# First attention: order of the output product's matmuls, pair by pair over four token tiles

### What does this kernel compute?

```python
att = jax.nn.softmax(att, axis=-1)
y = jnp.einsum('bhqk,bkhd->bqhd', att, v)
y = y.reshape(Bx, Tx, HD)
return y @ w_out                       # (512 x 1024) @ (1024 x 128) for each batch
...
x = x + _L0_attn_ref(_layernorm(x, axis=-1), ...)
```

### What was edited?

The two loops of `output` are exchanged: the pair is outside, the token tile inside. The wait before each matmul now asks for the division of just that pair and tile, and the bank is summed as one group.

```diff
             def output(s, b, rows):
                 s.work.wait_free(pe, b, "out")
                 bank = work[s.work.bank("out")]
-                for i in range(TILES):
-
-                    pe.wait_ge(s.rows.sem, s.rows.at(b, s.rows.per - TILES + i + 1))
-                    for k, (y, w) in enumerate(rows):
+                for k, (y, w) in enumerate(rows):
+                    for i in range(TILES):
+
+                        pe.wait_ge(s.rows.sem, s.rows.at(b, TILES * k + i + 1))
                         last = pe.matmul(bank[:, i * C:(i + 1) * C], y[:, i * P:(i + 1) * P], w,
-                                         start=k == 0, stop=k == len(rows) - 1)
+                                         start=k == 0 and i == 0, stop=k == len(rows) - 1 and i == TILES - 1,
+                                         skip_group_check=True)
                 last.then_inc(s.work.ready.sem, 1)
```

### What did one profiled run look like?

The page is one execution under the profiler, slowest core; times in us unless marked ns, Lnnn a source line. Parts: engine busy times, 40 slices in busy tenths (PEclk is TensorE's granted clock), DMA queues, the critical chain, the costliest instruction groups (busy, mean ns, idle before and its releaser), DMA issues.

```text
span 1130.8 us, 20110 instructions
## 1 busy us (share of the span) xinstructions
PE 956.8 (85%) x6316; PEld 641.7 (57%) x6348; DVE 861.3 (76%) x2224; ACT 585.9 (52%) x1042; POOL 565.7 (50%) x958
## 2 busy tenths in 40 slices
PE   6899999999999989987888888762993778888888
PEld 3477777777677767765444545332881434444535
DVE  4879977998799968997798989843114799897953
ACT  3467745774677545762445445442540345555551
POOL 2188727873787467872434343214706644453330
PEclk9999999999999989998998988855995899999999
DMA  5000000000000000623303032003312531313101
GB/s 152 1 2 1 1 1 1 0 0 0 1 0 0 0 20 14 123 64 112 101 23 100 22 101 69 1 10 30 73 43 57 122 91 33 101 36 95 35 1 38
DMA packets 60048, 47.41 MB, mean 42 GB/s; under 512 B 14292, under 2 KB 56376, under 8 KB 59960
## 3 DMA queue, kind: packets, MB, share of 16 engines
q1 hardware_dynamic: 57272, 41.81, 13.9%
q0 software_dynamic: 2688, 4.54, 2.6%
HBM read 33.11 MB, written 12.58 MB: 40 GB/s over the span
## 4 chain that ended last, share of the span: by engine, by line
PE 54%; DVE 27%; issue 7%; POOL 4%; ACT 3%; DMA 3%; SPq 2%; another core or an unknown queue 0%; DVEq 0%; ACTq 0%; POOLq 0%
PE work L971 9%; PE scores L1009 8%; PE values L1031 8%; PE work L980 6%; DVE MX L1826 6%; PE values L1045 5%; PE work L1158 3%; PE scores L1005 3%; PE values L1381 3%; PE scores L1010 2%; DVE QS L1850 2%; DVE sums L1873 2%; DVE MX L1822 2%; DVE stats L1776 1%; DMA KS<-k_pieces 1%
## 5 line engine op out<-in xcount | busy, mean ns | idle before, releaser
L1561 ACT ACTIVATE PS<-scores 128x512 f32<-128x512 f32 x320 | 186.4, 599 | 184.0 <-PE scores L1005 181.9
L855 POOL TENSOR_SCALAR_AFFINE_SELECT PS<-PS 128x256 f32<-128x256 f32 (+1 forms) x320 | 117.5, 375 | 223.5 <-ACT PS L1561 221.7
L847 POOL TENSOR_TENSOR PL<-full,PH 128x512 fp32r<-128x512 f32 x160 | 205.8, 1286 | 29.3 <-POOL full L835 29.1
L1826 DVE TENSOR_REDUCE MX<-work 128x1 f32<-128x512 f32 (+2 forms) x384 | 176.9, 502 | 35.9 <-PE work L982 35.3
L980 PE MATMUL work<-KS,QS 72*128 72x512 bf16 (+3 forms) x512 | 140.9, 315 | 18.1 <-DMA KS<-k_pieces 8.9
L1536 ACT ACTIVATE full<-scores 128x512 f32<-128x512 f32 x160 | 95.4, 597 | 113.1 <-PE scores L1010 79.2
L1005 PE MATMUL scores<-QS,KS 108*128 108x384 bf16 (+3 forms) x512 | 130.0, 317 | 21.9 <-DVE QS L1850 11.3
L1818 DVE CUSTOM_DVE_ANT_0 work<-work,causal 128x128 f32<-128x128 f32 (+3 forms) x256 | 119.8, 500 | 27.0 <-PE work L980 25.2
L835 POOL TENSOR_SCALAR_AFFINE_SELECT PH<-PH 128x256 fp32r<-128x256 f32 (+1 forms) x160 | 60.1, 376 | 139.2 <-ACT PH L1537 138.9
L1873 DVE RECIPROCAL sums<-sums 128x128 f32<-128x128 f32 x128 | 120.5, 942 | 0.0
L1045 PE MATMUL values<-PS,VS 128*32 128x512 f32 (+3 forms) x1024 | 97.3, 483 | 8.6 <-POOL PS L855 8.5
(11 more groups left out here) (221 smaller groups left out, 2082.3 us busy)
## 6 DMA issues: line engine op xcount, KB each, us to landing
QS<-q_pieces SPq DMA_DIRECT2D x93, 96.0 KB
KS<-k_pieces SPq DMA_DIRECT2D x93, 96.0 KB
k_pieces<-piece SPq DMA_DIRECT2D x40, 128.0 KB, 2.4
q_pieces<-piece SPq DMA_DIRECT2D x24, 128.0 KB, 2.4
W<-in_w SPq DMA_DIRECT2D x1, 2048.0 KB, 8.1
exp_out<-sums SPq DMA_DIRECT2D x8, 256.0 KB, 2.3
rows_home<-yT SPq DMA_DIRECT2D x4, 256.0 KB, 2.3
out<-X SPq DMA_DIRECT2D x4, 256.0 KB, 2.3
```

Source lines behind the costliest of these rows:

```text
L847: nc.gpsimd.tensor_tensor(PL[:, n % P_RING, :], full[:, n % FULL_RING, :], PH[:, n % P_RING, :].bitcast(F32), ALU.subtract).then_inc(s.low ...
L855: nc.gpsimd.affine_select(blocks, blocks, [[0, blocks.shape[1]], [1, P]], ALU.is_ge, nought, base=0, channel_multiplier=-1).then_inc(s.cau ...
L1561: nc.scalar.activation(PS[:, n % PS_RING, :], st[n % ST_BANKS][:, :], ACT.Exp, scale=HD_S ** -0.5).then_inc(s.probs.sem, 1)
L1826: last = v.tensor_reduce(MX[:, g % 2, i, h % GROUP:h % GROUP + 1], src[:, c:c + w], AX_X, ALU.max, negate=True)
```

### How fast was the old version?

| what | value |
|---|---|
| median of three runs | 1137.45 us |
| the profiled execution: its own time | 1132.56 us |
| span of its profile | 1130.8 us |
| mean granted TensorE clock | 0.922 of full speed |
| PE busy | 956.8 us (85%) |
| DVE busy | 861.3 us (76%) |
| ACT busy | 585.9 us (52%) |
| POOL busy | 565.7 us (50%) |
| output product (L1158), share of the chain that ended last | 3% |

### What did the forecast say?

It took the unhidden hand-over between PE and DVE at each first-attention batch's end as the bound. Savings of 3 x 4.5 + 5.0 = 18.5 us, less 1 us for waits and collisions, gave 1120 us, range 1114 to 1129.

### Faster or slower?

The edit saved 1.6% of the run time.

The kernel after takes 1120.83 us (median of four runs, 1117.57 to 1122.33) against 1137.25 us before (median of four, 1134.0 to 1143.2). The ratio is 0.9841 with a 95% interval of 0.9811 to 0.9872: faster by 16.4 us (1.4%) by the two medians and by 1.6% by the ratio.

What follows compares the result with a forecast made beforehand.

Steps and rivals of the forecast that it cites:

- the idle time also costs clock: First-attention output product: granted clock fell to 0.57 in it; without the gap full clock throughout, otherwise only 11.2 us saved, 1126 us.
- The size of a matmul at full clock: Output product on PE: 0.2 us a matmul at clock 1.00, so 28 matmuls take 5.6 us.
- wait for the last division in every batch: Loop batches: the last four matmuls end 0.4 us behind the last division, at 158.4 instead of 163.55, 5.1 us saved.
- the work that DVE still had to do: Loop batches: about 1.8 us of DVE's own work after the divisions, so 4.5 us counted for each batch.
- the 5.0: Fourth batch: the last division at 510.72 decides, the product ends at 511.1 instead of 516.06, 5.0 us saved.
- The sum of the local gains: First attention: three loop batches at 4.5 us and the fourth at 5.0 us, together 18.5 us saved.
- The 1 us taken off for waits and late collisions: Whole kernel: 1 us deducted from the 18.5 us saved, which gives 1120 us.
- The strongest way to be slower: PE's queue: 112 added waits at 0.25 us cost 28 us against 18.5 saved, 1147 us; slower had chance 0.02.

### Why was the prediction right?

1120 us was forecast and 1120.83 us measured. The main cause of the gain: PE no longer stands idle before the output product of the first attention. Filling the gap saves its 2.5 us in each of three loop batches and 3.6 us in the fourth, 11.2 us in all. It also keeps the granted clock at 1.00 through the product, which against the first profile of the kernel before saves another 1.7 us in each loop batch (9.04 to 7.31 us) and 1.0 us in the fourth (8.75 to 7.74). With the new order but the old first wait the kernel took 1140.93 us, a ratio of 1.0007 to before (0.9975 to 1.0039); so it is the early start, and nothing else that this interval would show.

- That the idle time also costs clock, and that the clock would stay up without it: right, though not in every execution. In the first profile of the kernel before, the clock fell to 0.50, the 1.2 GHz level, in part of the product, and the product took 9.04 us. With 12 useless matmuls put into the gap and the old order kept, the clock stayed at 1.00 in all three loop batches and the product took 7.41 us. Over eight profiles the clock fell in 10 of 12 loop batches with the gap and in none of 12 without it. The Trainium skill, page "TensorE: Matmul & The Clock Gate", section "HAM oscillation — how this bites in real kernels", tells of a kernel whose TensorE waits between two bursts of matmuls, so that the next burst starts cold, at the lower clock. The trace agrees in part: the second burst did run at the low level, but in the first profile of the kernel before the fall came 0.4 to 1.4 us after it had begun, not at its start.
- The size of a matmul at full clock was the term that came out wrong. I took 0.2 us from 22 records in a window of 2.20 us. A window counts every record that touches it, also those begun before it and those that end behind it, and the records overlap. Start to start the records measure 0.112 us, a matmul 0.223 us, and the product 7.31 us where 6.4 follows from 0.2. The kernel after has the same 22 records in each 2.20 us at that pace. By the section "Wait — 56ns, not 53.3ns?" of the page "TensorE: Matmul & The Clock Gate" of the Trainium skill, a matmul of 128 columns comes every 55.6 ns warm and 106.7 ns cold. By its page "FP8 and Floating Point Precision", section "TensorE Precision Notes", true fp32 takes four passes. Four passes give 222 ns and 427 ns as estimates from those pages, and the trace agrees: 2 x 0.112 and 2 x 0.213 us.
- From that followed a second error: I had PE wait for the last division in every batch, with the product ending at 158.4 us in the first. The product is the longer one there; PE never waited, and it ended at 159.42. From the end of the work ahead of it to the product's end, each loop batch gained 4.4 us (11.56 to 7.15). The forecast had 5.1 and cut that to 4.5 for the work that DVE still had to do. That 4.5 lies so near 4.4 is partly luck, as it was the longer product that took the difference. In the fourth batch the last matmul did wait, for 0.17 us, and 4.8 us came of the 5.0.
- The sum of the local gains was 18.0 us (3 x 4.4 + 4.8) where I had 18.5. The 1 us taken off for waits and late collisions had no row behind it. The waits cost nothing: the fourth batch has 32 waits against constants, the loop batches 32 against register values, and both run at 0.112 us a record, the pace of before. The strongest way to be slower that I named, a hold of PE's queue at each of the 112 added waits, did not show at all; its price of 0.25 us a wait was assumed and stood in no row.
- That the forecast came within 1 us is luck in part: the medians are 16.4 us apart and the ratio makes it 18.1, with an interval of 14.6 to 21.5. In single profiles the parts move by more than the forecast missed. The first attention ended 21.0 us earlier in the first pair of profiles and 17.7 us in the second, where the local gains were 17.4 us, since the kernel before kept its clock in one loop batch and lost more in the fourth.
- What is left open is the part behind the first attention. It took 3.1 to 10.8 us longer after the change than before it, in two pairs of profiles, at a lower mean clock. A kernel whose first attention ended as late as before's also had a long rest (622.4 us), so an earlier end isn't needed to make it long. Whether a few microseconds of it are a real price was not settled.

### What carries over to other kernels?

A short wait of TensorE inside a dependent chain can cost more than its own length: here 2.5 us of idle time cost 1.6 us more in the product behind it, in most executions. Look at the granted clock in the microseconds behind a gap, in more than one profile, and price it with both. Where a sum has many terms and only the last is late, put the late one last for all outputs; the extra waits on semaphores that are already satisfied were free here, between fp32 matmuls of 0.22 us. Take the pace of a stream of short instructions from starts or from a whole group's length, never from a count in a narrow window, in which overlapping records are counted at both ends.

### What did the runs show of the hardware?

- A gap of 2.5 us ahead of the product was followed by low clock in 10 of 12 loop batches over four profiles. In the first profile of the kernel before it came 2.9 to 3.9 us after PE went idle, when PE was already busy again. In the other two batches the same gap left the clock at 1.00 and the product at 7.41 us. Gaps of 3.6 us or more ahead of the fourth batch's product were followed by low clock in 4 of 4; a gap of 0.85 us there, seen once, left the clock at 1.00.
- One program's time moves from run to run, and the low clock falls in other places each time. Two executions of the very same kernel before differ by 1.7 us at the end of the first attention (516.1 and 514.4 us), and by 3.8 us in the rest (614.7 and 618.5 us), with the same instructions.
- One matmul instruction group may cover the whole bank with four interleaved sums, started by the first matmul alone. The Trainium skill, page "PSUM — Partial Sum Buffer", section "The four PSUM rules", explains why that holds: the starting matmul clears the written-marks of the whole bank, and a later one overwrites where the mark is clear and adds where it is set. No trace shows the marks; that the interleaving costs no time is shown by the kernel with the new order and the old first wait, whose product took the same 9.04 us as before.
